# Row maxima turned on VectorE and ordered through DRAM instead of a TensorE transpose, with single-matmul causal masks

## The edit

The maxima no longer go over TensorE: VectorE's transpose turns each 32 x 32 block of `nsplit` in place (the partitions of a block of queries then hold the 32 columns), one DMA writes the 128 partitions with 128 bytes each to DRAM in the order column, block, query, and two DMAs read two rows of 4 KB each back to `qa`. SyncE waits for the first of these between its issues, and the loads of group s+3 (before: s+4) are put between the two. The "max" entry stands right after "B1" in the step. The causal mask of a tile is one matmul instead of two, with 64 rows that stand for pairs of queries. The keys have a fourth stored part, so that one DMA loads 32 partitions and a group takes four load DMAs of 128 KB instead of eight of 64 KB.

```diff
 EPS = 1e-5
 SCALE = float(HD) ** -0.5
...
 FIRST = ("B1", "B0", "A1", "C", "A0")
-STEP = ("B1", "p0", "av0", "p2", "B0", "av1", "p4", "max", "A1", "turn", "C", "p6", "project", "unit",
+STEP = ("B1", "max", "p0", "av0", "p2", "B0", "av1", "p4", "A1", "turn", "C", "p6", "project", "unit",
         "av3", "av2", "p8", "A0")
...
                 uses += [("p2", s, int(what[1:])), ("p2", s, int(what[1:]) + 1)]
-            elif what == "max" and s + 1 < NN:
-                uses += [("max", s + 1)]
             elif what == "unit" and unit_of(s) is not None:
...
                 uses += [(what, batch_of(s))]
-    return [("max", 0)] + uses
+    return uses
...
     q_rows = nc.dram_tensor("q_rows", (B, 2, 128, T), f32, kind="Internal").ap()
-    k_rows = nc.dram_tensor("k_rows", (B, 3, 128, T), f32, kind="Internal").ap()
+    max_rows = nc.dram_tensor("max_rows", (2, 32, 4, 32), f32, kind="Internal").ap()
+    k_rows = nc.dram_tensor("k_rows", (B, 4, 128, T), f32, kind="Internal").ap()
...
         ident = sb("ident", [128, 128])
-        halves = sb("halves", [128, 2, 128], bf16)
-        future = sb("future", [128, 2, 128], bf16)
+        of_query = sb("of_query", [128, 128], bf16)
+        of_key = sb("of_key", [128, 128], bf16)
         cos = sb("cos", [128, T])
...
         nsplit = sb("nsplit", [128, 2, 32])
-        nmax_t = sb("nmax_t", [32, 2, 128], f32r)
+        nmax_t = sb("nmax_t", [128, 2, 32])
         o_raw = sb("o_raw", [128, T])
...
         ps_v = [single[0], single[1]]
-        ps_x1t, ps_fv = single[0:2], [single[2], ps_av]
         ps_k, ps_r = [pair[s][:, 0:512] for s in range(2)], [pair[s][:, 512:1024] for s in range(2)]
...
             "q_mul qs_mul k_mul ks_mul q_ps qs_ps k_ps ks_ps v_ps v_ready "
-            "pair_full pair_free ns_merged ns_hi ns_ready max_ps max_kept unit_ps unit_kept sum_ps z_ready "
+            "pair_full pair_free ns_merged ns_hi ns_ready max_kept max_out unit_ps unit_kept sum_ps z_ready "
             "p2_ready exp_done v_slot mask_done av_done o_ready den_ready "
...
+        last_sum = turn_of["project", B - 1] % 3
+        ps_x1t = [single[(last_sum + 1) % 3], single[(last_sum + 2) % 3]]
+        ps_fv = [single[last_sum], ps_av]
         def turns(eng, turn, lead):
...
-        LOADS = 8 * 16
+        LOADS = 4 * 16
         PARKED = (16, 32)
...
                 for a in range(2):
-                    def rows(parts, first):
-                        return parts[bb, first:first + 2].rearrange("r (d h) t -> (r d) (h t)", d=HD)[
-                            :, (G * cc + 2 * a) * T:(G * cc + 2 * a + 2) * T]
-                    for w in range(2):
-                        to = slice(64 * a + 16 * w, 64 * a + 16 * w + 16)
-                        sp.dma_start(ka[to, cc, :].bitcast(f32), rows(k_rows, w)).then_inc(qk_ld[cc], 16)
-                        sp.dma_start(qa[to, cc, :].bitcast(f32), rows(q_rows, 0)).then_inc(qk_ld[cc], 16)
+                    to, at = slice(64 * a, 64 * a + 32), (G * cc + 2 * a) * T
+                    def rows(parts):
+                        return parts[bb].rearrange("r (d h) t -> (r d) (h t)", d=HD)[:, at:at + 2 * T]
+                    sp.dma_start(ka[to, cc, :].bitcast(f32), rows(k_rows)).then_inc(qk_ld[cc], 16)
+                    sp.dma_start(qa[to, cc, :].bitcast(f32),
+                                 rows(q_rows).unsqueeze(0).to_broadcast((2, 2 * HD, 2 * T))).then_inc(qk_ld[cc], 16)
...
                                  split[:, u, s].bitcast(f32)).then_inc(parked[u][s], 16)
-                sp.dma_start(k_rows[n, 2], split[:, 1, s, 0].bitcast(f32)).then_inc(parked[1][s], 16)
+                sp.dma_start(k_rows[n, 2:4].rearrange("a p t -> p a t"),
+                             split[:, 1, s, ::-1].bitcast(f32)).then_inc(parked[1][s], 16)
             load(3)
             for s in range(-1, NN):
-                maxed, far = s + 1, s + 4
+                maxed, far = s + 1, s + 3
                 if maxed < NN:
                     cc = maxed % NG
                     sp.wait_ge(S["max_kept"], maxed + 1)
-                    for a in range(2):
-                        sp.dma_start(qa[64 * a + KS:64 * a + KM, cc, :].bitcast(f32).rearrange("k (x q) -> k x q", q=128),
-                                     nmax_t[16 * a:16 * a + 16, maxed % 2, :].bitcast(f32)).then_inc(max_ld[cc], 16)
-                if s >= 0 and far < NN:
-                    if s == 0:
+                    if maxed >= 2:
+                        sp.wait_ge(max_ld[(maxed - 2) % NG], MAXIMA * ((maxed - 2) // NG + 1))
+                    sp.dma_start(max_rows[maxed % 2].rearrange("j g q -> g j q"),
+                                 nmax_t[:, maxed % 2, :]).then_inc(S["max_out"], 16)
+                if s >= 1 and far < NN:
+                    if s == 1:
                         for u in range(2):
...
                     load(far)
+                if maxed < NN:
+                    sp.wait_ge(S["max_out"], 16 * (maxed + 1))
+                    for a in range(2):
+                        sp.dma_start(qa[64 * a + KS:64 * a + KM, cc, :].bitcast(f32),
+                                     max_rows[maxed % 2, 16 * a:16 * a + 16].rearrange("(k x) g q -> k (x g q)", k=2)
+                                     ).then_inc(max_ld[cc], 16)
                 if s >= 0:
...
             pe.wait_ge(S["v_ready"], B)
-            pe.wait_ge(S["masks"], 2)
+            pe.wait_ge(S["masks"], 8)
             pe.wait_ge(S["consts_in"], 16)
...
                     else:
-                        name = {"max": "max_kept", "unit": "unit_kept", "turn": "ot_ready", "project": "z_ready"}[what]
+                        name = {"unit": "unit_kept", "turn": "ot_ready", "project": "z_ready"}[what]
                         pe.wait_ge(S[name], n + 1)
...
-            def causal(bank, a, to):
+            def causal(a, to):
                 rows = slice(64 * a, 64 * a + 64)
-                for k in range(2):
-                    mask = future[rows, k, :]
-                    if len(to.shape) == 3:
-                        mask = mask.unsqueeze(1).to_broadcast((64, 2, 128))
-                    mm = pe.matmul(to, halves[rows, k, :], mask, start=False, stop=(k == 1), skip_group_check=True)
-                return mm
+                keys = of_key[rows, :]
+                if len(to.shape) == 3:
+                    keys = keys.unsqueeze(1).to_broadcast((64, 2, 128))
+                return pe.matmul(to, of_query[rows, :], keys, start=False, stop=True, skip_group_check=True)
...
                     for a in range(2):
-                        mm = causal(banks, a, banks[:, 512 * a + 384:512 * a + 512])
+                        mm = causal(a, banks[:, 512 * a + 384:512 * a + 512])
                 elif use[0] == "B":
...
                     for a in range(2):
-                        mm = causal(banks, a, banks[:, 512 * a:512 * a + 512].rearrange(
+                        mm = causal(a, banks[:, 512 * a:512 * a + 512].rearrange(
                             "p (k q) -> p k q", q=128)[:, 0:4:3])
...
                     for a in range(2):
-                        mm = causal(banks, a, banks[:, 512 * a:512 * a + 512].rearrange(
+                        mm = causal(a, banks[:, 512 * a:512 * a + 512].rearrange(
                             "p (b k q) -> p b k q", b=2, k=2)[:, :, 1])
                 mm.then_inc(S["pair_full"], 1)
-            def maxima(n):
-                bank = take("max", n)
-                pe.wait_ge(S["ns_ready"], n + 1)
-                pe.transpose(bank[0:32, 0:128], nsplit[:, n % 2, :], ident[:, :]).then_inc(S["max_ps"], 1)
...
                             first_pass(s + 2, what)
-                    elif what == "max":
-                        if 0 <= s + 1 < NN:
-                            maxima(s + 1)
                     elif what == "unit":
...
                             av(s - 1, int(what[2]))
-                    elif 0 <= s < NN:
+                    elif what[0] == "p" and 0 <= s < NN:
                         second_pass(s, int(what[1]))
...
             def maxima(n):
-                dve.wait_ge(S["max_ps"], n + 1)
-                if n >= 2:
-                    dve.wait_ge(max_ld[(n - 2) % NG], MAXIMA * ((n - 2) // NG + 1))
-                dve.tensor_copy(nmax_t[:, n % 2, :], bank_of("max", n)[0:32, 0:128]).then_inc(S["max_kept"], 1)
+                dve.wait_ge(S["ns_ready"], n + 1)
+                after(dve, S["max_out"], 16 * (n - 1))
+                dve.transpose(nmax_t[:, n % 2, :], nsplit[:, n % 2, :]).then_inc(S["max_kept"], 1)
...
             pool.memset(qa[:, :, :].bitcast(f32), 0.0).then_inc(S["rows_set"], 1)
-            pool.memset(halves[:, :, :], 0.0).then_inc(S["fills"], 1)
-            pool.memset(future[:, :, :], 0.0).then_inc(S["fills"], 1)
+            pool.memset(of_query[:, :], -2.0 ** 88).then_inc(S["fills"], 1)
+            pool.memset(of_key[:, :], 0.0).then_inc(S["fills"], 1)
             pool.wait_ge(S["fills"], 7)
```

(21 more changed lines are left out.)

## What the kernel has to compute

```python
qkv = jnp.einsum('bti,oi->bto', x, W_qkv)
q, k, v = jnp.split(heads(qkv), 3, axis=1)          # (8, 16, 512, 8) each
q, k = _apply_rope(q, cos_sin), _apply_rope(k, cos_sin)
scores = jnp.einsum('bhqd,bhkd->bhqk', q, k) / np.sqrt(8)
scores = jnp.where(causal[None, None], scores, -jnp.inf)
attn = jax.nn.softmax(scores, axis=-1)
o = jnp.einsum('bhqk,bhkd->bhqd', attn, v)
x = _layernorm(x + einsum('bti,oi->bto', o, W_out))
# then: x = _layernorm(x + sigmoid(xr @ W_r.T) * (relu(xk @ W_k.T)**2 @ W_v.T))
```

## Baseline

| | |
|---|---|
| time, median of 3 runs | 393.4 us (392.5 to 393.57) |
| the profiled execution | 393.15 us, its span 391.4 us, mean granted TensorE clock 0.928 |
| busy over the span | PE 339.7, DVE 309.1, ACT 235.5, PEld 196.0, POOL 164.9 us |
| 160 to 240 us (steady steps) | PE 79.75, DVE 69.81, ACT 57.95, PEld 45.22, POOL 32.25 us; DMA share 0.30, clock 1.00 |
| four steady steps | 31.9 us (the same weighted sum is in the chain at 185.94 and at 217.86) |
| 20 to 40 us (first stage) | PE 15.56, DVE 15.16 us; DMA share 0.99, 310 GB/s |
| 60 to 68 us (first groups) | PE 7.30 of 8 us; clock 0.50 |
| the chain of waits | PE 68%, DVE 11%, issue 6%, SPq 4%, DMA 3% |

### Profiler output for the unedited kernel

The page is one execution under the profiler, slowest core; times in us unless marked ns, Lnnn a source line. Parts: engine busy times, 40 slices in busy tenths (PEclk is TensorE's granted clock), DMA queues, the critical chain, the costliest instruction groups (busy, mean ns, idle before and its releaser), DMA issues.

```text
span 391.4 us, 8969 instructions
## 1 busy us (share of the span) xinstructions
PE 339.7 (87%) x3184; PEld 196.0 (50%) x3184; DVE 309.1 (79%) x486; ACT 235.5 (60%) x432; POOL 164.9 (42%) x284
## 2 busy tenths in 40 slices
PE   5977969999999999999999999999999884977710
PEld 2533535555556555555556555655555433644600
DVE  2886898688888988888989888898888325499974
ACT  2332313476767777677777676777767763655533
POOL 8554621334433443343433443334333330466633
PEclk9998985699999999999999999999999996599975
DMA  4599990223433232322432333233240100000007
GB/s 147 180 277 334 322 313 26 60 61 89 107 76 84 62 83 70 94 63 64 103 83 60 85 91 77 58 86 78 69 103 5 31 0 2 1 0 0 3 0 215
DMA packets 25850, 35.83 MB, mean 92 GB/s; under 512 B 5328, under 2 KB 15312, under 8 KB 25808
## 3 DMA queue, kind: packets, MB, share of 16 engines
q1 hardware_dynamic: 25808, 35.28, 31.9%
HBM read 22.15 MB, written 12.58 MB: 89 GB/s over the span
## 4 chain that ended last, share of the span: by engine, by line
PE 68%; DVE 11%; issue 6%; SPq 4%; DMA 3%; ACT 3%; POOL 2%; DVEq 1%; POOLq 0%; ACTq 0%
PE ps_av L425 20%; PE single L387 16%; PE pair L348 12%; PE pair L334 7%; PE single L451 2%; DVE nmax L652 2%; PE single L434 2%; PE pair L298 2%; PE single L376 2%; DMA sin<-in_rope_sin 2%; PE single L441 1%; DMA xt<-in_x_t 1%; PE single L496 1%; DVE x L737 1%; DVE rot_b L648 1%
## 5 line engine op out<-in xcount | busy, mean ns | idle before, releaser
L553 ACT ACTIVATE probs<-single 128x512 f32<-128x512 f32 x320 | 173.5, 597 | 76.6 <-PE single L387 74.9
L652 DVE TENSOR_REDUCE nmax<-pair 128x8 f32<-128x1024 f32 (+2 forms) x160 | 190.5, 1221 | 30.3 <-PE pair L334 29.9
L892 POOL TENSOR_SCALAR_AFFINE_SELECT probs<-probs 128x512 f32<-128x512 f32 x128 | 80.0, 637 | 151.3 <-ACT probs L553 151.2
L387 PE MATMUL single<-qa,ka 64*128 64x384 f32 (+3 forms) x512 | 87.7, 374 | 2.2 <-ACT probs L553 1.4
L425 PE MATMUL ps_av<-probs,vs 128*32 128x512 f32 (+3 forms) x1024 | 89.5, 445 | 0.1
L387 PEld LDWEIGHTS single<-qa,ka 64*128 64x128 f32 x512 | 48.4, 190 | 64.3 <-ACT probs L553 55.6
L348 PE MATMUL pair<-ka,qa 62*128 62x512 f32 (+3 forms) x512 | 74.5, 356 | 5.0 <-DVE nmax L652 2.6
L334 PE MATMUL pair<-future,halves 64*128 64x256 bf16 (+1 forms) x640 | 59.9, 263 | 0.0
L348 PEld LDWEIGHTS pair<-ka,qa 62*128 62x128 f32 x512 | 46.4, 195 | 15.1 <-issue 6.0
L298 PE MATMUL pair<-xt,wqk_t 128*128 128x512 f32 x64 | 32.5, 655 | 9.9 <-DMA xt<-in_x_t 9.9
L425 PEld LDWEIGHTS ps_av<-probs,vs 128*32 128x32 f32 x1024 | 22.3, 108 | 20.3 <-issue 15.2
(11 more groups left out here) (73 smaller groups left out, 309.4 us busy)
## 6 DMA issues: line engine op xcount, KB each, us to landing
ka<-k_rows SPq DMA_DIRECT2D x128, 64.0 KB, 2.6
qa<-q_rows SPq DMA_DIRECT2D x128, 64.0 KB, 2.7
q_rows<-split SPq DMA_DIRECT2D x8, 512.0 KB, 4.1
k_rows<-split SPq DMA_DIRECT2D x8, 512.0 KB, 4.2
xt<-in_x_t SPq DMA_DIRECT2D x8, 256.0 KB, 4.9
k_rows<-split SPq DMA_DIRECT2D x8, 256.0 KB, 4.7
z_all<-in_x SPq DMA_DIRECT2D x8, 256.0 KB, 3.0
out<-z_all SPq DMA_DIRECT2D x4, 512.0 KB, 4.3
```

What stands on the lines that cost most here:

```text
L387: return pe.matmul(bank_of("p2", n, t)[:, at:at + T - 128 * j], ka[rows, cc, tok + 128 * j:tok + 128 * j + 128], qa[rows, cc, tok + 128 * ...
L553: act.activation(probs[:, n % 2, t, :], bank_of("p2", n, t)[:, :], ACT.Exp, scale=SCALE).then_inc(S["exp_done"], 1)
L652: return dve.tensor_reduce(dst, src, AX.X, ALU.max, negate=True)
L892: pool.affine_select(out=view, in_=view, compare_op=ALU.is_ge, fill=0.0, base=0, pattern=[[0, view.shape[1]], [1, 128]], channel_multiplie ...
```

## Timing with the edit

Slower: a run takes 32.7% more time than it did.

The changed kernel took 522.33 us (median of 4 runs, 521.09 to 524.21) beside 393.49 us for the kernel before: a ratio of 1.327, 95% interval [1.3195, 1.3339]. It is slower by 129 us.

A forecast was written before the change was run, and what follows sets the result against it. The prediction took waits for the returning maxima and later loads, not TensorE, to set a period of 7.9 to 8.3 us: 393.4 + 3 (steady steps) + 2 (start), about 398 us, range 380 to 410.

The forecast's parts named there:

- The direction: Whole kernel: predicted slower at 398 us; chances 0.55 for slower, 0.37 for faster, 0.08 for no change.
- the landing of the loads: Steady steps: a 64 KB load lands in 2.6 us, so the load three groups ahead lands at 200.4 to 201.2.
- The late issue of the loads: Steady steps: loads issued one step later land just when their first pass needs them; period 7.9 to 8.3 us.
- The two hops of the maxima: Second pass of a steady step: first DMA issued near 195.6, the returning DMAs land near 201.1.
- The other side of the forecast: Steady steps: hops with issues take 5.0 us instead of 5.5, loads don't delay them; period about 7.4, time near 380 us.
- What TensorE sheds: TensorE, each step: 0.4 us for ten mask matmuls, 0.28 us for the transpose; about 22 us over 32 steps.
- The fourth key part: Start of the kernel: 2 MB more stores at about 310 GB/s, 6.8 us if all shows, counted as 2.

## Review

### Why the prediction was wrong in size, and where it was right

The main cause of the 129 us is one access pattern: the query load that repeats 16 rows as a leading dimension of 2. It ran at a DMA share of 0.13 and 51 GB/s, as much as two engines of sixteen give, and landed up to 7.5 us after its issue, where the loads before took 2.6. With two plain loads of 16 partitions in its place the kernel took 402.2 us; with the repetition as the inner dimension, the same bytes and the same number of DMAs, 396.6 us.

- **The direction** was right, and so was the kind of limit: the forecast said that a wait for a DMA, not TensorE, would set the length of a step. It named the loads and the maxima; it was the loads, for which the first pass waited 78.6 us between 100 and 420 us, the second pass only 0.5 us for the maxima. The forecast of 398 us, range 380 to 410, missed by 124 us.
- **The step that failed** is the landing of the loads: "a 64 KB load in 2.6" us was carried over from loads of 16 partitions to one whose pattern is 2 x 16 rows, as if the pattern didn't count. The landing took 6.6 to 7.5 us. With that number the forecast's own argument comes near the result: the last load, issued by 198.3 us, lands 7.5 us later at 205.8, 12.6 us after the start of the second pass at 193.19. Traced were 12.3 us: 2.3 from the first pass to the transpose, 2.5 for the transpose and the issues, 7.5 for the landing. The mean step was 11.83 us, against the 7.9 to 8.3 forecast.
- **The late issue of the loads**, one step later than before and behind the maxima, was priced at a step of 7.9 to 8.3 us instead of 7.98. With the narrow load repaired this came out: 8.06 us (repetition inside) and 8.28 us (two loads) a step, and 396.6 and 402.2 us in all, on both sides of the 398 us. The lateness takes back all that TensorE sheds: with two plain loads, issued a step earlier and behind the returning maxima, the kernel takes 379.6 us, 22.6 less than with two plain loads issued late.
- **The narrow load costs more in the changed kernel** than in the kernel before, where it cost 44 us alone. With the loads issued late it cost 120 us (402.2 to 522.3). With the loads issued a step earlier it still cost 91 us (379.6 to 471.1, the latter a single run), so the lateness is only part of the difference. In that run SyncE waited 5.7 us a step for the maxima to reach DRAM, against 1.5 us behind plain loads: the first of the two hops is a small transfer that the narrow loads hold up.
- **The two hops of the maxima** were feared to land near 201.1, when the second pass wants them. With plain loads they are no limit: TensorE waited 1.1 us for them in 220 us, and the second hop is issued 2.46 us after the first. The other side of the forecast, "near 380 us" if the hops are short and the loads don't delay them, is what the kernel with two plain, earlier loads reached; there no load is issued between the hops.
- **What TensorE sheds** was counted as 0.4 us for the masks and 0.28 us for the transpose a step, 22 us in all. The masks alone gave 0.13 us a step and 5 us: that term was too large by a factor of three. All that stays of the change when the loads are plain and early gave 0.51 us a step and 12 us.
- **The fourth key part**, 2 MB more to store while the DMA engines are nine tenths busy, was priced at 2 us. It shows nothing: with two plain loads the first maxima leave at 60.4 us, and with the repetition inside at 59.9, against 60.4 before. The 9.6 us that the first stage did lose came with the narrow loads issued in it: in the kernel before, these alone cost that stage 6.7 us.
- **The clock** was left out. TensorE stood 3 us in most steps, the granted clock was 0.50 behind such a wait, and its mean over the run fell from 0.928 to 0.815; the widest value matmuls took 961 ns on average instead of 619. Most of this lies beside the landing of the load. On the loop itself lie the matmuls of the first pass: 0.79 and 0.26 us in the step where they ran at the lower clock, 0.51 and 0.14 us in the next. What the clock added in all wasn't isolated.

### What to carry to other kernels

Merging DMAs saves issues, but look at the outermost dimension of both access patterns before trusting the old landing time: here a repetition written outermost ran at the rate of two DMA engines of sixteen, and written inside it landed in 2.9 us. A landing time belongs to the shape as well as to the bytes, and a low DMA share while an engine waits for a large DMA is the sign of a narrow one. When a transfer is moved behind another in one engine's program order, draw the loop that this closes and add up its lengths; here the earlier issue of the loads was worth 22.6 us, more than the 12 us gained in the end over the kernel before.

### What was not expected of the hardware

- A load with a leading dimension of 2 moved 51 GB/s at a share of 0.13, where 128 KB of the same rows with 16 outermost landed in 2.9 us.
- Small DMAs behind such a load are late as well: the hop of the maxima to DRAM, 16 KB, was waited for 5.7 us a step, and 1.5 us behind plain loads.
- VectorE's transpose of 128 x 32 float32 in blocks of 32 took 202 ns, less than the 278 ns of the copy out of the bank that it replaced.
- 2 MB more of stores in a stage whose DMA share was 0.99 cost no time that can be seen: with two plain query loads the rate in 20 to 40 us was 336 GB/s, where it was 310 before.
